# An attention block with a routed expert block: where two residual passes run, and how the gathers are issued

## The edit

The residual pass of group 0 goes to POOL, ahead of its first product of the second pipeline, with `h2` of group 0 as the intermediate tile. VectorE waits for it before `v_x1(0)`. The residual pass of group 7 stays on VectorE, but its three operations are issued one each in steps 7, 8 and 9 of the second pipeline, in place of all in step 4. POOL issues the first 14 gathers as before; gather t from 14 on waits until the up products of item t - 14 are done.

```diff
+FIRST = 14
...
+            gp.wait_ge(S["rows_done"], 1)
+            gp.wait_ge(S["xn1"], 1)
+            link(gp.tensor_tensor(bgroup(h2, 0), xn[:, 0], row4(rA[:, 0, :]), ALU.mult))
+            link(gp.tensor_tensor(bgroup(h2, 0), bgroup(h2, 0), row4(rD[:, 0, :]), ALU.add))
+            gp.tensor_tensor(bgroup(x_sb, 0), bgroup(x_sb, 0), bgroup(h2, 0), ALU.add).then_inc(S["acc0_done"], 1)
+
             def qprime(g):
...
             for t in range(NP):
+                if t >= FIRST:
+                    gp.wait_ge(S["up_ready"], t - FIRST + 1)
                 gather(t)
...
+            def v_acc_step(g, k):
+                b = g // GB
+                if k == 0:
+                    dve.wait_ge(S["rows_done"], 1)
+                    link(dve.tensor_tensor(t2[:, :, :], xn[:, g], row4(rA[:, b, :]), ALU.mult))
+                elif k == 1:
+                    link(dve.tensor_tensor(t2[:, :, :], t2[:, :, :], row4(rD[:, b, :]), ALU.add))
+                else:
+                    link(dve.tensor_tensor(bgroup(x_sb, g), bgroup(x_sb, g), t2[:, :, :], ALU.add))
+
             def v_acc(g):
...
+                for k in range(3):
+                    v_acc_step(g, k)
...
             def v_x1(g):
+                if g == 0:
+                    dve.wait_ge(S["acc0_done"], 1)
...
                 if s == 1:
                     v_ksum(1)
                     prep_scales()
-                    v_acc(0)
...
                 if 0 <= s - 2 < G:
                     v_u1(s - 2)
+                if G - 1 <= s < G + 2:
+                    v_acc_step(G - 1, s - G + 1)
                 if 0 <= s - 3 < G:
                     v_u2(s - 3)
                 if 2 <= s <= 3:
                     v_acc(2 * s - 2)
-                if s == 4:
-                    v_acc(G - 1)
```

More of the change, by code:

```diff
@@ L181, in build @@
         names = """ld_c ld_mod ld_wq ld_attn ld_moe consts
-            silu_exp silu_done mod_cols cols_ready mod_rows rows_read sums_ready wmT_ready wmT_done wmw1_ready wmx_done qb_ready prep_done rows_done
+            silu_exp silu_done mod_cols cols_ready mod_rows rows_read sums_ready wmT_ready wmT_done wmw1_ready wmx_done qb_ready prep_done rows_done acc0_done
             stats1 rs1 xn1 xn1_pool tx hT_done q_ready neg_done exp_done feat_done tf ft_done gt_done
@@ L1114, in centre_router @@
                 dve.tensor_copy(cR[:, :, :].rearrange("p b e -> p (b e)"), pH1[:, 416:416 + B * E]).then_inc(S["wgc_done"], 1)
-            def v_acc(g):
[L1117 to L1121, removed]
+            def v_acc_step(g, k):
[7 more added lines that the diff above has]
+                    link(dve.tensor_tensor(bgroup(x_sb, g), bgroup(x_sb, g), t2[:, :, :], ALU.add))
+            def v_acc(g):
+                for k in range(3):
+                    v_acc_step(g, k)
             for s in range(G + 1):
```

## What the kernel has to compute

```python
h = _layernorm(x, axis=-1) * (1 + ca) + sa
x = x + ga * _L0_attn_ref(h, Wq, Wm, W1, W2, g1, b1, g2, b2)   # h + LN(msg) + LN(mlp(msg))
h = _layernorm(x, axis=-1) * (1 + cb) + sb
x = x + gb * _L0_ffn_ref(h, Wg, W1, W2)                        # top-k choice, one expert a token
```

## The kernel as it stood

| what | value |
|---|---|
| median of 3 runs | 237.78 us |
| the profiled execution, its own time | 238.62 us |
| its span in the profile | 236.9 us |
| mean granted TensorE clock | 0.885 |
| PE busy | 182.4 us (77%) |
| DVE busy | 176.8 us (75%) |
| POOL busy | 147.7 us (62%) |
| ACT busy | 121.2 us (51%) |

### One profiled run, no edit

The page is one execution under the profiler, slowest core; times in us unless marked ns, Lnnn a source line. Parts: engine busy times, 40 slices in busy tenths (PEclk is TensorE's granted clock), DMA queues, the critical chain, the costliest instruction groups (busy, mean ns, idle before and its releaser), DMA issues.

```text
span 236.9 us, 4475 instructions
## 1 busy us (share of the span) xinstructions
PE 182.4 (77%) x1161; PEld 143.5 (61%) x1161; DVE 176.8 (75%) x664; ACT 121.2 (51%) x390; POOL 147.7 (62%) x233
## 2 busy tenths in 40 slices
PE   0868989969978999957387678896789966998600
PEld 0635758947758888856234265654579756997500
DVE  1889988998899998799988988999218991554400
ACT  2159984444655789971887873334234421443100
POOL 8698820356437576662399990027777777777771
PEclk9999999997999999995557557999999995899965
DMA  5895000000010000000057334006347756555210
GB/s 173 257 282 176 0 3 1 3 0 0 1 47 0 0 4 0 1 3 0 0 147 207 93 89 133 3 0 183 104 116 207 203 142 194 147 157 166 80 46 22
DMA packets 22009, 20.09 MB, mean 85 GB/s; under 512 B 2464, under 2 KB 19360, under 8 KB 21984
## 3 DMA queue, kind: packets, MB, share of 16 engines
q1 hardware_dynamic: 19328, 14.29, 20.0%
q0 software_dynamic: 2240, 5.51, 8.0%
q10 hardware_dynamic: 416, 0.01, 0.1%
HBM read 13.51 MB, written 6.29 MB: 84 GB/s over the span
## 4 chain that ended last, share of the span: by engine, by line
DVE 40%; PE 34%; issue 8%; POOL 6%; ACT 6%; DMA 3%; DVEq 1%; POOLq 1%; SPq 0%
DVE scr L1289 6%; DVE x_sb L1169 5%; PE pH L962 5%; POOL out_dram L424 4%; PE pQ L971 4%; PE pQ L869 3%; PE pH L792 3%; PE pQ L803 3%; DVE bn L1010 3%; DVE rows L1018 2%; DVE t L1120 2%; PE pQ L784 2%; POOL rs L295 2%; DMA x_sb<-in_L_attn_x_dram 2%; PE pH L859 2%
## 5 line engine op out<-in xcount | busy, mean ns | idle before, releaser
L421 POOL DMA_INDIRECT rows<-table_dram,gidx x28 | 29.8, 1063 | 24.2 <-DVE gidx L1381 16.0
L424 POOL DMA_INDIRECT out_dram<-rows,gidx x28 | 27.3, 976 | 8.5 <-issue 6.7
L640 ACT ACTIVATE u<-pH 128x256 f32<-128x256 f32 x35 | 13.5, 384 | 30.1 <-PE pH L962 30.1
L962 PE MATMUL pH<-x_sb,hid 128*128 (+1 forms) x140 | 24.2, 298 | 5.8 <-DMA hid<-in_L_ffn_W_dram 5.2
L1430 DVE SCALAR_TENSOR_TENSOR t<-pQ,wslot,scr 128x128 f32<-128x128 f32 x35 | 12.2, 348 | 18.1 <-PE pQ L971 18.0
L375 POOL TENSOR_TENSOR scr<-feat,z 128x512 f32<-128x512 f32 x8 | 9.7, 1208 | 24.7 <-DVE z L1148 24.7
L962 PEld LDWEIGHTS pH<-x_sb,hid 128*128 128x128 f32 x140 | 19.6, 203 | 7.7 <-issue 7.4
L971 PE MATMUL pQ<-ew,u 128*128 (+1 forms) x140 | 23.1, 289 | 1.2 <-ACT u L640 0.8
L971 PEld LDWEIGHTS pQ<-ew,u 128*128 128x128 f32 x140 | 19.5, 201 | 2.9 <-issue 1.9
L526 ACT ACTIVATE sqj<-pQ 128x128 bf16<-128x128 f32 x60 | 15.9, 283 | 8.1 <-PE pQ L784 4.8
L295 POOL TENSOR_TENSOR yr<-yv,neghalf 128x4 f32<-128x4 f32 x16 | 17.2, 1076 | 1.3
(11 more groups left out here) (327 smaller groups left out, 522.4 us busy)
## 6 DMA issues: line engine op xcount, KB each, us to landing
hid<-in_L_ffn_W_dram SPq DMA_DIRECT2D x35, 128.0 KB, 2.6
table_dram<-x_sb SPq DMA_DIRECT2D x9, 256.0 KB, 2.8
x_sb<-in_L_attn_x_dram SPq DMA_DIRECT2D x8, 256.0 KB, 5.3
table_dram<-rows SPq DMA_DIRECT2D x7, 256.0 KB, 2.3
ew<-in_L_ffn_W_dram SPq DMA_DIRECT2D x2, 512.0 KB, 9.1
w1d<-in_L_ffn_W_dram SPq DMA_DIRECT2D x1, 1024.0 KB, 10.6
rows<-table_dram,gidx POOLq DMA_INDIRECT x28, 3.2
out_dram<-rows,gidx POOLq DMA_INDIRECT x28
```

What stands on the lines that cost most here:

```text
L421: gp.indirect_dma_start(row[:, t, :], None, table[:, :], bass.IndirectOffsetOnAxis(gidx[:, t:t + 1], 0)).then_inc(gathered[t], 16)
L424: gp.indirect_dma_start(out.rearrange("b l d -> (b l) d"), bass.IndirectOffsetOnAxis(gidx[:, t:t + 1], 0), row[:, t, D:2 * D], None).then_ ...
L962: mm = te.matmul(pH[i % 2][:, f * P:(f + 1) * P], wcur[:, i % RW, f * P:(f + 1) * P], xt[:, bass.ds(i - e, 1), :], start=True, stop=True)
```

## Timing with the edit

The kernel needs nearly the same time, 0.47% less.

The changed kernel takes 237.07 us (median of 32 runs, 235.75 to 238.62), against 237.86 us for the kernel before (median of 32 runs beside it). The ratio of the two sets of runs is 0.9953, with a 95% interval of 0.9936 to 0.9971: faster by about 1.1 us, between 0.7 and 1.5 us. (The two medians alone lie 0.8 us apart.)

The account below looks back on a forecast made before the run. VectorE's pace from 40 to 75 us and POOL's unbroken gathers and scatters bound the kernel. -2.1 + 0.9 - 0.7 + 0.7 = -1.2 us, plus some tenths, made a 1.4 us gain: 236.4 us, between 234.6 and 238.2.

Parts of the forecast that it names:

- faster by over 0.5%: Whole kernel: the outcome given chance 0.52, against 0.37 for within 0.5% and 0.11 for slower.
- Two stretches matter: VectorE sets the second pipeline's pace from 40 to 75 us; POOL issues 28 gathers and 28 scatters without a pause.
- 2.1 us leave VectorE for group 0: At 46 us, three operations of 0.7 us leave VectorE for idle POOL; 0.9 us counted lost beside POOL's operations.
- three meetings: VectorE additions beside POOL products take 1.43 us instead of 0.69; cost up to 2.2 us, against 0.77 us idle.
- Group 7 gives only 0.7 us: Step 4: 2.1 us leave VectorE, but TensorE waits only 0.66 us for x1, so about 0.7 us is gained.
- 0.7 us are lost again: Step 9: group 7's last operation returns where VectorE shows no idle time, 0.7 us lost; two others fit idle time.
- The gather waits don't bind: Item 0's up products end at 175.14 us, gather 14 starts at 177.10; later gathers keep over 1 us of margin.
- the way to 239.2 us: Slower case: POOL's operations cost VectorE the full 1.4 us; items 1 to 2 us later delay gather 16 and following.
- Some tenths more that an earlier pipeline may win: Added gain of some tenths of a us from an earlier pipeline, taking the forecast gain to 1.4 us.
- the sum of -1.2: Total of the terms for both groups' passes: -2.1 + 0.9 - 0.7 + 0.7 = -1.2 us.

## Looking back

### Why the prediction came out right, and which terms were off

The main cause: the residual pass of group 0 left VectorE in a stretch where VectorE sets the pace. With that pass moved to POOL and nothing else changed, the time fell to 0.9956 of before (interval 0.9932 to 0.9981); the whole change gave 0.9953 (237.07 us against 237.86, about 1.1 us by the ratio). The pass of group 7 spread alone gave 1.0008 (0.9988 to 1.0029), and the change without the gather waits 0.9941 (0.9918 to 0.9964): neither brings the gain.

The prediction was 236.4 us, a gain of 1.4 us. Its likeliest outcome, faster by over 0.5%, is not what the ratio shows, 0.47%, though the interval reaches to both sides of 0.5%. In what follows x1(g) is the first addition of group g's normed products in the second pipeline. Its starts are counted from an early operation of VectorE that all kernels share. Since TensorE's granted clock fell (a dip) between 53 and 58 us in both traces of before, to 0.71 and 0.70 of full speed, 1.35 us are taken off its later starts where the text says "equal clock"; this figure is an estimate, the difference at x1(0) from the kernel with group 7's pass spread alone, whose clock was 1.00 there (32.22 against 30.87 us).

Point by point:

- *Two stretches matter: VectorE from 40 to 75 us, and POOL's unbroken row of gathers and scatters.* This held. In the changed kernel POOL still issues from the first gather to the last scatter without a pause, 73.1 us against 72.9, so the end moves with the first gather.
- *2.1 us leave VectorE for group 0, of which 0.9 us are lost since POOL's operations slow VectorE's.* The mechanism held, but the loss was forecast too small. Without the pass on any engine, x1(0) came 2.18 us earlier than in the kernel that has it on VectorE with an equal clock (28.69 against 30.87 us); with it on POOL, 1.01 us earlier (29.86). The loss is 1.17 us. The forecast had no row for its 0.9 us: three meetings of 0.74 us, less the idle 0.77 us, are about 1.4 us. There were not three meetings but two. POOL's first operation ran beside a VectorE operation with an operand in PSUM, which kept its 0.69 us; the other two met a multiplication and an addition with both operands in SBUF, which took 1.60 and 1.65 us in place of 0.7. That is 1.88 us more, less the 0.77 us in which VectorE had waited, 1.1 us. The two ended 0.54 and 0.56 us after POOL's operation did (38.80 against 38.26, 40.49 against 39.93), so they rather stood still while POOL worked than ran slowly. The Trainium skill, "SBUF — State Buffer", section "SBUF: two separate sides", says that VectorE and GpSimd share one pair of ports as an exclusive lock, which a VectorE operation with two SBUF inputs wants too, and that the loser blocks for the whole instruction. The trace agrees: 1.60 and 1.65 us for two such operations, 0.69 us for the one that reads PSUM.
- *Group 7 gives only 0.7 us, since TensorE waits no longer than that for the x1 of its step, and 0.7 us are lost again when one of its operations comes back at the end of the pipeline.* With that pass alone spread, TensorE's transposes of x1(1) came 0.82 us earlier than before at an equal clock (41.34 against an estimated 42.16), and waited for nothing. The operation that came back made the way from x1(5) to x1(6) 6.40 us in place of 5.67, 0.73 us lost. The time confirmed it: 1.0008 (0.9988 to 1.0029). In an execution with a dip at 63 to 68 us even the gain is missing: there x1(2) came at 44.17 us with group 7's pass spread and at 44.16 without, and the search, ten rounds on VectorE behind the pipeline, started 0.81 us later.
- *The gather waits don't bind.* They didn't. The margin of gather 14 was 1.96 us and the smallest, of gather 16, 1.37 us; the pace was 1.25 us with the waits and without. So the way to 239.2 us that the prediction feared did not open; of its other half, POOL's operations costing VectorE 1.4 us in place of 0.9, about half came true with 1.17 us.
- *Some tenths more that an earlier pipeline may win.* This is the step that failed. Nothing was won; something was given back. Against before at an equal clock the search starts 1.10 us earlier (83.29 against an estimated 84.39), close to the sum of -1.2. Between the search start and the first gather the changed kernel then took 42.01 us where before took 41.28.

Where that 0.7 us goes is seen on TensorE, which has dense expert products in its stream between the small products that the slot count needs. The timelines of PE and DVE before, between 143 and 151 us, and then after, between 141 and 150 us:

```profile
143.16 1.10 PE L859 MATMUL pF<-h2T,w1d 128*128 128x512 f32 x2
143.34 0.42 DVE L1326 TENSOR_TENSOR eq<-pr,pG 128x256 bf16<-128x256 f32 x1 [0.42 <-PE pG L903]
...
150.32 0.42 DVE L1349 TENSOR_TENSOR place<-rank,pT 128x256 f32<-128x256 bf16 x1 [0.21 <-PE pH L923]
```

```profile
141.33 2.05 PE L868 MATMUL pF<-h2T,w1d 128*128 128x512 f32 x2
141.52 0.42 DVE L1343 TENSOR_TENSOR eq<-pr,pG 128x256 bf16<-128x256 f32 x1 [0.62 <-PE pG L912]
...
149.03 0.42 DVE L1366 TENSOR_TENSOR place<-rank,pT 128x256 f32<-128x256 bf16 x1 [0.74 <-PE pH L932]
```

The same two products took 2.05 us in place of 1.10. VectorE waited 0.62 us in place of 0.42 for the small product ahead of them, and 0.74 us in place of 0.21 for the counts behind them: together the 0.73 us. Two windows of each trace, from 137 to 147 us and from the search start to the first gather, before and then after (length, busy times of PE, PEld, DVE, ACT and POOL, then the granted clock, DMA share and GB/s):

```profile
137.00:147.00 10.00, 8.10 (x33) 5.77 (x34) 8.62 (x38) 5.26 (x18) 5.00 (x6) 0.67 0.45 131
116.84:158.12 41.28, 32.22 (x158) 19.60 (x156) 37.00 (x173) 25.49 (x80) 24.04 (x23) 0.70 0.33 96
```

```profile
137.00:147.00 10.00, 8.40 (x30) 5.85 (x31) 8.37 (x33) 3.96 (x13) 2.90 (x3) 0.50 0.27 79
114.80:156.81 42.01, 32.10 (x158) 19.71 (x156) 36.98 (x173) 25.50 (x80) 23.97 (x22) 0.70 0.33 95
```

From 137 to 147 us the granted clock is 0.50 after the change, the lower of its two levels (1.2 of 2.4 GHz) throughout; before it was 0.67, in both traces that were taken. Over the whole way from the search start to the first gather it is 0.70 in both. So the changed kernel did not get less of the full clock there: the full clock lay elsewhere, and not on these products. In the five other traces of changed or partly changed kernels the clock from 137 to 147 us was 0.50 to 0.54, and the way from search to first gather 41.6 to 42.1 us. This comes from the traces; no run moved the products to test it.

What the prediction left out altogether is the clock as a source of spread. A dip in the second pipeline costs 1.1 to 1.4 us, as much as the change brings, and comes in some executions of one and the same kernel and not in others. Read naively, the first two traces say that the search starts 2.45 us earlier (85.74 against 83.29); 1.35 us of it is a dip that fell into one trace and not into the other. The Trainium skill, "TensorE: Matmul & The Clock Gate", section "What's actually happening", says of the start of a kernel that the point at which the clock switches differs from run to run. The traces show the like here in mid-kernel: the changed kernel had 1.00 between 63 and 68 us in one and 0.81 in the other.

So the sum is not closed. At an equal clock the first gather starts 0.37 us earlier (125.30 against an estimated 125.67); in the two traces as they are, with the dip in that of before, 1.72 us earlier (127.02). The measured 1.1 us lies between, and which share of it is the clock's is not shown. That the forecast of 1.4 us came near it is in part luck: two things that it did not have, the 0.7 us given back behind the search and the dips, worked in opposite directions in these traces.

### What to carry to other kernels

Moving an elementwise pass from a full VectorE to an idle POOL is worth its time less the meetings. Count only those of POOL's operations that will run beside VectorE operations with both inputs in SBUF; each such meeting made VectorE's operation 0.9 us longer here. Place them beside operations that read PSUM, or ahead of a wait, if you can. Taking work off one engine in a pipelined step gains about the wait of the next engine in that step: TensorE had waited 0.66 us, and of the 2.1 us removed 0.82 us were gained, which a single operation put back later cost again. Before two single traces are subtracted, compare the granted clock stretch by stretch: a product at nearly twice its length behind the same wait (2.05 and 1.13 us here) goes with the clock (0.71 and 1.00), and may not be the change's doing. Two traces whose clock fell at the same place compare better than two whose clock did not.

### What the runs showed of the hardware

- POOL's operation is held up as well: its third operation took 1.60 us in place of the 1.27 us of the one before it, beside VectorE's multiplication and first addition (1.60 and 1.65 us).
- Identical instructions behind the same waits (0.99 and 0.98 us) ran once with the clock at 0.71 and once at 1.00, and took 2.05 or 1.13 us. Between 41 us and the dip of the kernel before TensorE had no wait longer than this 0.99 us.
- A wait that is already fulfilled costs POOL nothing that shows between indirect DMAs: 0.30 us from one to the next, with it and without.
